# A fused cross-attention and mixture-of-experts kernel: new order of heads, router work and transition, 16-bit one-hots, folds on VectorE in the first group, ring of eight gated results

## The diff under test

- The one-hots are laid out with the choice as the innermost index, and both sides of the comparison are 16-bit: `expert_no` and `rank_no` (new constants) against `e6` (the expert number, `epart` divided by 4096) and `rank6`. The table's matmuls then read `rank_hot` and `token_hot` with a stride of six elements. `decode` has one instruction more and runs at the start of the next group.
- The folds of chunks 0 to 3 (group 0) are made by VectorE, the others by GpSimd as before.
- The transposes and copies of q, the copies of `o`, the router work (`x2`, `stats2`, `norm2`, `scale2`, transposes, softmax, scores) are put at other heads, most of them one earlier; the q transposes come later (heads 7, 11 and 14 in place of 4, 8 and 12).
- The transition holds 6 shared items in place of 11. Only the first three go by Tanh and GpSimd (`he_pool`); the other three go by Silu and VectorE, with the Silu table loaded ahead of item 3. The order of steps on all engines is new: `scale2` of the last group stands right behind the first `hidden` of GpSimd, transposes and logits come earlier.
- `F_LAST` is 8 in place of 5, so that 18 shared items (16 before) lie between the experts.
- The ring `ye` has 8 buffers in place of 4.

```diff
-YE_R = 4
+YE_R = 8
+FOLD_BY_DVE = (0, 1, 2, 3)
-F_FIRST = 11
-F_LAST = 5
+F_FIRST = 6
+F_TANH = 3
+F_LAST = 8
...
-        iota_r = sb("iota_r", [P, CAP])
+        rank_no = sb("rank_no", [P, CAP, TOPK], F16)
+        expert_no = sb("expert_no", [P, E, TOPK], F16)
...
-        rank6 = sb("rank6", [P, GB, TOPK])
-        e_hot = sb("e_hot", [P, 2, TOPK, E], F16)
-        token_hot = sb("token_hot", [P, 2, TOPK, E], F16)
-        rank_hot = sb("rank_hot", [P, 2, TOPK, CAP], F16)
+        e6 = sb("e6", [P, GB, TOPK], F16)
+        rank6 = sb("rank6", [P, GB, TOPK], F16)
+        e_hot = sb("e_hot", [P, 2, E, TOPK], F16)
+        token_hot = sb("token_hot", [P, 2, E, TOPK], F16)
+        rank_hot = sb("rank_hot", [P, 2, CAP, TOPK], F16)
...
 # GpSimd
-                if n % CH == CH - 1 and n >= 2 * CH - 1:
+                if n % CH == CH - 1 and n >= 2 * CH - 1 and n // CH - 1 not in FOLD_BY_DVE:
                     half(n // CH - 1)
...
-                if n % H == 11 and n > H:
+                if n % H == 10 and n > H:
                     scale2(n // H - 1)
             hidden(0)
+            scale2(GROUPS - 1)
             hidden(1)
             hidden(2)
-            scale2(GROUPS - 1)
-            for i in (3, 4, 5, 6):
-                hidden(i)
-            hidden(7)
-            hidden(8)
-            hidden(9)
-            hidden(10)
...
 # VectorE
+                dve.tensor_scalar(e6[:, :, :], kbig[:, :, :], -BIG, 1.0 / STEP, ALU.add, ALU.mult).then_inc(decoded, 1)
...
-                dve.tensor_tensor(e_hot[:, t % 2, :, :], iota_c[:, :].unsqueeze(1).to_broadcast([P, TOPK, E]),
-                                  epart[:, j, :].unsqueeze(2).to_broadcast([P, TOPK, E]),
-                                  ALU.is_equal).then_inc(ehot_ready, 1)
+                dve.tensor_tensor(e_hot[:, t % 2, :, :], expert_no[:, :, :],
+                                  e6[:, j, :].unsqueeze(1).to_broadcast([P, E, TOPK]), ALU.is_equal
+                                  ).then_inc(ehot_ready, 1)
...
-                dve.tensor_tensor(rank_hot[:, t % 2, :, :], iota_r[:, :].unsqueeze(1).to_broadcast([P, TOPK, CAP]),
-                                  rank6[:, j, :].unsqueeze(2).to_broadcast([P, TOPK, CAP]), ALU.is_equal
+                dve.tensor_tensor(rank_hot[:, t % 2, :, :], rank_no[:, :, :],
+                                  rank6[:, j, :].unsqueeze(1).to_broadcast([P, CAP, TOPK]), ALU.is_equal
                                   ).then_inc(rhot_ready, 1)
+
+            def fold(c):
+                dve.wait_ge(y_used, CH * (c + 1))
+                part = prod_flat[:, (c % 2) * CH * LA * PAIRS:(c % 2 + 1) * CH * LA * PAIRS]
+                n = CH * LA * PAIRS // 2
+                dve.tensor_tensor(part[:, 0:n], part[:, 0:n], part[:, n:2 * n], ALU.add).then_inc(dve_half, 1)
...
 # VectorE, transition
+            decode(g - 1)
+            onehots(t - 4)
             gated_first(0)
-            onehots(t - 4)
             onehots(t - 3)
             for j in range(GB):
                 x2(t + j)
                 stats2(t + j)
             moments2(g)
             gated_first(1)
+            onehots(t - 2)
             finish(0)
-            onehots(t - 2)
+            onehots(t - 1)
             gated_first(2)
             finish(1)
-            onehots(t - 1)
-            gated_first(3)
             largest(g)
-            finish(2)
             best(g)
             choose(g)
-            gated_first(4)
-            finish(3)
+            hidden(3)
+            finish(2)
             keys_of(g)
             decode(g)
             onehots(t)
-            gated_first(5)
...
             onehots(t + 1)
             onehots(t + 2)
             onehots(t + 3)
-            gated_first(8)
-            finish(7)
+            hidden(4)
+            finish(3)
             dve.wait_ge(table_done, B)
...
 # TensorE
-                    last = pe.matmul(TABLE, lhsT=rank_hot[:, t % 2, k, :], rhs=token_hot[:, t % 2, k, :],
+                    last = pe.matmul(TABLE, lhsT=rank_hot[:, t % 2, :, k], rhs=token_hot[:, t % 2, :, k],
...
-                if n in (4, 8, 12):
-                    transpose_q(n // 4)
+                if n in (7, 11, 14):
+                    transpose_q((n - 4) // 3)
...
 # TensorE, transition: new order
+            up(0); sum_over_i(CHUNKS - 1); table(t - 4); hidden_in(0); transpose_o(g); up(1); down(0); table(t - 3)
+            up(2); hidden_in(1); transpose_xf(g, 0); transpose_xf(g, 1); table(t - 2); down(1); table(t - 1)
+            logits(g); hidden_in(2); down(2); up(3); up(4); ranks(g); hidden_in(3); down(3)
+            table(t); table(t + 1); table(t + 2); table(t + 3); up(5); hidden_in(4); down(4)
+            for i in range(5, F_FIRST):
+                if i + 1 < F_FIRST:
+                    up(i + 1)
+                hidden_in(i)
+                down(i)
```

More of the change, by code:

```diff
@@ L190, in build @@
             "ln1_stat", "ln1_aggr", "ln1_var", "ln1_rstd", "ln1_scale", "xn_ready", "q_transposed", "q_ready")]
-        kv_ready, conv_done, y_used, pool_half, osum_done, o_ready, o_tr = [sem(n) for n in (
-            "kv_ready", "conv_done", "y_used", "pool_half", "osum_done", "o_ready", "o_transposed")]
+        kv_ready, conv_done, y_used, pool_half, dve_half, osum_done, o_ready, o_tr = [sem(n) for n in (
+            "kv_ready", "conv_done", "y_used", "pool_half", "dve_half", "osum_done", "o_ready", "o_transposed")]
         x2_done, ln2_stat, ln2_aggr, ln2_var, ln2_rstd, ln2_scale, xf_ready = [sem(n) for n in (
@@ L212, in adds_before, with folds_before @@
             return sum(sum_of(d) == i for d in range(e))
+        def folds_before(c, by_dve):
+            return sum((d in FOLD_BY_DVE) == by_dve for d in range(c))
         def wait_he(eng, n):
             if n > 0:
-                eng.wait_ge(he_pool, min(n, F_FIRST))
-            if n > F_FIRST:
-                eng.wait_ge(he_ready, n - F_FIRST)
+                eng.wait_ge(he_pool, min(n, F_TANH))
+            if n > F_TANH:
+                eng.wait_ge(he_ready, n - F_TANH)
         block = stack.enter_context(nc.Block())
@@ L299, in more_constants @@
                                    base=1 - P, pattern=[[0, P]], channel_multiplier=1).then_inc(s_setup, 1)
-                for to, step, first, lane in ((iota_c, -int(STEP), E * int(STEP), 0), (iota_r, 1, 0, 0),
+                for to, step, first in ((rank_no, 1, 0), (expert_no, -1, E)):
+                    pool.iota(to[:, :, :], pattern=[[step, to.shape[1]], [0, TOPK]], base=first, channel_multiplier=0,
+                              allow_small_or_imprecise_dtypes=True).then_inc(s_setup, 1)
+                for to, step, first, lane in ((iota_c, -int(STEP), E * int(STEP), 0),
                                              (tokval, P, 1, 1), (spare, 0, TOKENS + 1, 1)):
@@ L499, in keys_of @@
                 if g:
-                    dve.wait_ge(decoded, 3 * g)
+                    dve.wait_ge(decoded, 4 * g)
                 for j in range(GB):
@@ L510, in decode @@
                 dve.tensor_scalar(kbig[:, :, :], keys[:, :, 0:TOPK], BIG, None, ALU.add).then_inc(decoded, 1)
-                dve.wait_ge(decoded, 3 * g + 1)
+                dve.wait_ge(decoded, 4 * g + 1)
                 dve.tensor_scalar(epart[:, :, :], kbig[:, :, :], -BIG, None, ALU.add).then_inc(decoded, 1)
-                dve.wait_ge(decoded, 3 * g + 2)
+                dve.tensor_scalar(e6[:, :, :], kbig[:, :, :], -BIG, 1.0 / STEP, ALU.add, ALU.mult).then_inc(decoded, 1)
+                dve.wait_ge(decoded, 4 * g + 2)
@@ L524, in onehots, with rank_onehot @@
+            def rank_onehot(t):
+                g, j = divmod(t, GB)
+                dve.wait_ge(decoded, 4 * g + 4)
                 if t >= 2:
                     dve.wait_ge(table_done, t - 1)
-                dve.tensor_tensor(rank_hot[:, t % 2, :, :], iota_r[:, :].unsqueeze(1).to_broadcast([P, TOPK, CAP]),
-                                  rank6[:, j, :].unsqueeze(2).to_broadcast([P, TOPK, CAP]), ALU.is_equal
+                dve.tensor_tensor(rank_hot[:, t % 2, :, :], rank_no[:, :, :],
+                                  rank6[:, j, :].unsqueeze(1).to_broadcast([P, CAP, TOPK]), ALU.is_equal
@@ L528, in onehots @@
                                   ).then_inc(rhot_ready, 1)
+            def onehots(t):
+                expert_onehot(t)
+                rank_onehot(t)
+            def fold(c):
[3 more added lines that the diff above has]
+                dve.tensor_tensor(part[:, 0:n], part[:, 0:n], part[:, n:2 * n], ALU.add).then_inc(dve_half, 1)
             def gated_first(i):
@@ L572, in between @@
                 if g >= 2 and d < 4:
+                    if d == 0:
+                        decode(g - 2)
                     onehots(t - GB + d)
+                if d in (3, 4):
+                    x2(t + 2 * (d - 3))
+                    x2(t + 2 * (d - 3) + 1)
                 if d in (4, 5):
[L575 to L579, removed]
```

(120 more changed lines are left out.)

9 lines of the change are left out of this document (2 added, 7 removed).

## The computation

```python
# x: (16, 128, 256); k = v = ctx, q = layernorm(x); 16 heads of 8 channels
kv = einsum('bhil,bhjl->bijhl', k, v)
y  = causal_conv(kv, ssm_kernel)                     # by FFT over 512 points
out = einsum('bijhl,bhil->bjhl', y + kv * D, q)
x = x + out

xf = layernorm(x).reshape(2048, 256)
scores = softmax(xf @ gate_w.T)                      # 64 experts
gate_vals, idx = top_k(scores, 6)
# position of each (token, choice) within its expert, by a cumulative count
buf[expert, position] = token                        # 64 x 128 slots
xe = xf_padded[buf]
h  = silu(xe @ w1[e].T) * (xe @ w3[e].T)             # 176 hidden
ye = h @ w2[e].T
routed = sum over the six choices of gate * ye[expert, position]
z = (silu(xf @ sw1.T) * (xf @ sw3.T)) @ sw2.T        # shared network, 352 hidden
x = x + routed + z
```

## Where the time went without the edit

| what | value |
|---|---|
| time, median of 3 runs | 460.66 us (459.79 to 460.77) |
| time of the profiled execution | 459.03 us |
| span of the profiled execution | 457.2 us |
| mean granted TensorE clock | 0.937 of full speed |
| TensorE busy (matmul) | 381.7 us, 83% of the span |
| VectorE busy | 208.3 us, 46% |
| ScalarE busy | 131.4 us, 29% |
| GpSimd busy | 289.8 us, 63% |
| TensorE busy in the window 150 to 180 us | 24.62 of 30 us |
| TensorE busy in the window 180 to 195 us | 11.10 of 15 us |
| TensorE busy in the window 240 to 360 us | 112.81 of 120 us |
| TensorE busy in the window 420 to 457.2 us | 17.51 of 37.2 us |

### One profiled run, no edit

How to read it: one execution, slowest core, us unless ns; L and a number is a source line. 1 busy time by engine, 2 the same in 40 slices (tenths; PEclk the granted TensorE clock), 3 DMA queues, 4 the chain that set the end, 5 groups by cost and what they waited for, 6 DMA issues and landing times.

```text
span 457.2 us, 6504 instructions
## 1 busy us (share of the span) xinstructions
PE 381.7 (83%) x1888; PEld 296.8 (65%) x1888; DVE 208.3 (46%) x643; ACT 131.4 (29%) x398; POOL 289.8 (63%) x318
## 2 busy tenths in 40 slices
PE   1569989699789969686999989999998898999920
PEld 0558878598688846453777667666765676777720
DVE  5644476984984872551232232232322232323354
ACT  2135014104113324233333233223333222333200
POOL 6759987669758120116576777778777687887510
PEclk9969999889979996997999999999999999999975
DMA  8999971000100100102699999999989987555479
GB/s 294 374 386 302 286 201 58 1 1 1 58 1 0 60 1 1 57 1 79 161 267 279 268 235 244 234 247 263 254 234 267 254 215 172 89 93 85 57 219 344
DMA packets 45362, 75.97 MB, mean 166 GB/s; under 512 B 4912, under 2 KB 27952, under 8 KB 45200
## 3 DMA queue, kind: packets, MB, share of 16 engines
q1 hardware_dynamic: 33040, 56.68, 38.5%
q0 software_dynamic: 12288, 18.88, 22.9%
HBM read 57.81 MB, written 17.73 MB: 165 GB/s over the span
## 4 chain that ended last, share of the span: by engine, by line
DMA 25%; PE 14%; POOL 8%; issue 8%; DVE 2%; ACT 1%; SPq 0%; DVEq 0%; POOLq 0%; ACTq 0%
DMA routed_sum<-prod,slot_token 18%; PE bank L943 7%; DMA qT<-token_rows,slot_token 6%; PE bank L966 5%; POOL qT L374 4%; POOL routed_sum L384 4%; DMA kv<-routed_sum 1%; DVE prod L553 1%; PE bank L953 1%; PE bank L976 1%; SPq L269 0%; DVE kv L671 0%; ACT xn L752 0%; PE bank L924 0%; ACT token_hot L731 0%
## 5 line engine op out<-in xcount | busy, mean ns | idle before, releaser
L384 POOL DMA_INDIRECT routed_sum<-prod,slot_token x64 | 101.5, 1585 | 41.9 <-DVE prod L553 22.2
L943 PE MATMUL bank<-w_sb,xn 128*128 128x352 f32 x256 | 88.6, 469 | 0.3 <-DVE he L542 0.3
L553 DVE TENSOR_SCALAR prod<-bank,qT 128x256 f32<-128x256 f32 x64 | 31.0, 484 | 108.8 <-DMA routed_sum<-prod,slot_token 88.3
L374 POOL DMA_INDIRECT qT<-token_rows,slot_token x64 | 67.9, 1061 | 19.7 <-issue 14.5
L318 POOL TENSOR_TENSOR kv<-kT 128x256 f32<-128x256 f32 (+1 forms) x128 | 64.4, 532 | 23.5 <-PE bank L855 23.5
L428 DVE TENSOR_TENSOR prod<-bank,qT 128x128 f32<-128x128 f32 (+1 forms) x192 | 51.5, 325 | 36.1 <-PE bank L855 35.7
L746 ACT ACTIVATE ge<-bank 128x176 f32<-128x176 f32 x85 | 27.0, 318 | 139.0 <-PE bank L943 139.0
L966 PE MATMUL bank<-wb_sb,xn 96*128 96x256 f32 x256 | 65.9, 379 | 0.0
L943 PEld LDWEIGHTS bank<-w_sb,xn 128*128 128x128 f32 x256 | 49.5, 194 | 18.5 <-issue 1.5
L542 DVE TENSOR_TENSOR he<-ge,bank 128x176 f32<-128x176 f32 x85 | 28.4, 334 | 49.9 <-ACT ge L746 49.4
L966 PEld LDWEIGHTS bank<-wb_sb,xn 96*128 96x128 f32 x256 | 43.5, 190 | 3.5
(11 more groups left out here) (99 smaller groups left out, 498.4 us busy)
## 6 DMA issues: line engine op xcount, KB each, us to landing
w_sb<-in_wa SPq DMA_DIRECT2D x64, 352.0 KB, 5.3
wb_sb<-in_wb SPq DMA_DIRECT2D x64, 192.0 KB, 5.5
routed_sum<-blank SPq DMA_DIRECT2D x2, 2176.0 KB, 20.3
token_rows<-rows SPq DMA_DIRECT2D x16, 160.0 KB, 1.9
T<-in_taps SPq DMA_DIRECT2D x4, 512.0 KB, 7.0
T<-routed_sum SPq DMA_DIRECT2D x4, 512.0 KB, 5.1
X<-in_x SPq DMA_DIRECT2D x1, 1536.0 KB, 12.4
kT<-in_ctx SPq DMA_DIRECT2D x1, 1536.0 KB, 15.4
```

The costliest lines, as they stand in the source:

```text
L374: pool.indirect_dma_start(out=xe[:, s, :], out_offset=None, in_=xf_dram, in_offset=bass.IndirectOffsetOnAxis(ap=slot_token[:, e:e + 1], ax ...
L384: pool.indirect_dma_start(out=acc_dram[i], out_offset=bass.IndirectOffsetOnAxis(ap=slot_token[:, e:e + 1], axis=0), in_=ye[:, e % YE_R, :] ...
L553: dve.tensor_scalar(ye[:, e % YE_R, :], YE(i)[:, 0:L], xe[:, e % XR, L + e:L + e + 1], None, ALU.mult).then_inc(ye_ready, 1)
L943: last = pe.matmul(HH[i % 2][:, 0:2 * FI], lhsT=xeT[:, e % 2, k, :] if routed else xfT(e // 2, k), rhs=w_sb[:, e % WR, k * 2 * FI:(k + 1) ...
```

## A guess before measuring

The prediction took the last group's router chain to bound the transition and TensorE (94% busy) the expert stage. Terms: 460.7 - 6.5 - 10 + 4.5 + 3 - 4 - 4 = 443.7 us; predicted 443.5, range 432 to 454 us.

## Measured

Run time went down by 6.6%.

| what | before | after |
|---|---|---|
| time, median of 4 runs | 460.23 us (458.18 to 460.77) | 429.58 us (426.65 to 431.94) |
| ratio after to before | | 0.9339, 95% interval 0.9268 to 0.9409 |
| profiled execution, its span | 459.03, 457.2 us | 428.32, 426.4 us |
| mean granted TensorE clock | 0.937 | 0.966 |
| last ranks of the head loop (of group 2) begin on TensorE | 153.36 us | 139.81 us |

The change is 30.7 us faster.

What follows compares the result with a forecast made beforehand.

Steps and rivals of the forecast that it cites:

- The transition: Between head loop and first gather: GpSimd's queue before the first gather gives 6.5 us, the router chain 10 us less.
- its 10 us: Last group's chain from `rows` to `slot_token`, 31.5 us: half the items gone, earlier logits, cheaper one-hots give 10 us less.
- The logits: Last group's router chain: they come late before; coming earlier was part of the estimated 10 us less.
- the moved items: Shared items taken from the transition: five come back later, each at 2.27 us of TensorE.
- The two items between the experts: Expert stage: two moved shared items lie between the experts and cost TensorE time, +4.5 us.
- The three items at the end: Behind the last expert: 6.8 us more TensorE work, hidden only in part under last adds and reading back, +3 us.
- The ring: Expert stage: eight buffers let VectorE and so TensorE run further ahead of the adds, 4 us less waiting for gathered rows.
- The head loop: Head loop: later q transposes, earlier router steps and less folding on GpSimd give 4 us.
- The wait for the normed input: Head loop, before the q transposes: TensorE waits 17.4 us, 9.6 of it at the start, where nothing changes.

## Looking back

### Why the prediction missed: right direction and right transition, too small a sum

The prediction was 443.5 us (432 to 454); measured were 429.58 us, against 460.23 before. The main cause of the gain is the transition: with the old one put back alone the kernel took 447.48 us, 17.9 us of the 30.7. The rest lies almost wholly in the head loop. With the q transposes put back alone it took 434.65 us (5.1), with 32-bit one-hots 433.8 us (4.2), with all folds on GpSimd 431.5 us (1.9, within the spread). The four sum to 29.1 us. That they come so close is in part luck: the ranges of these last three overlap that of the changed kernel (426.65 to 431.94 us). The profile with the old q transposes shows 3.8 us of delay at the end of group 1, and 3.6 us more at a lower clock in groups 2 and 3.

**The transition (16.5 us forecast; 17.1 by the traces, 17.9 by the run with the old one).** The main mechanism was right, not each of its parts. GpSimd no longer stands in line behind shared items when `slot_token` is ready: the gap to the first gather fell from 6.5 to 1.2 us. From the last ranks of the head loop to `slot_token` it took 48.4 us before and 36.6 after. Of these 11.7 us, 5.0 lie before `rows` (16.9 to 11.9 us: `scale2` no longer behind GpSimd's products), and 7.3 between the rank product `Z` and `slot_token` (13.6 to 6.2 us: four one-hots in a row, no shared items between them). The forecast looked for its 10 us behind `rows`, where the chain gave 6.8 (31.5 to 24.7 us). The logits, which were to come earlier, gave nothing: from `rows` to `top` it takes 10.4 us in place of 9.0.

**What the shorter chain is worth.** The prediction priced the shorter chain and the moved items apart. They belong together: with 11 items again ahead of the first expert, but in the new order, the kernel had the short chain (37.4 us to the first gather) and took 442.55 us, only 4.9 us less than with the old transition. The other 13.0 us came from taking five items out of the way of the first add.

**The two items between the experts (+4.5 us forecast, nothing measured).** The prediction took TensorE, 94% busy, for the bound of the expert stage. From first to last add it took 214.4 us before, 212.6 after, 213.9 and 213.0 in the two kernels with 16 items between, and 212.6 with a ring of four. Two items more or less, 4.5 us of TensorE, don't show. TensorE's idle time in this stretch fell, from 10.3 to 7.4 us. So the premise that TensorE bounds the expert stage was wrong, though at 205 of 212.6 us busy it has little left to give. GpSimd's own instructions fill most of the stretch: 64 adds of 1.585 us, 56 gathers of 1.06 us and some 120 gaps of 0.30 us are 197 of 212.6 us. That GpSimd sets this pace fits every run, but is argued and not shown: no run shortened its instructions. A rival is untested, the transfers themselves. Between 240 and 360 us the DMA engines' busy share was 0.96 before and 0.92 after, with the same weights and rows to move in every kernel, and after the change GpSimd waited 14.7 us for earlier adds to land.

**The three items at the end (+3 us forecast, +2.7 measured)** between the last add and the end. Right.

**The ring (-4 us forecast, nothing measured).** With the ring of four put back alone the kernel took 429.35 us, the same as with eight. VectorE's waits for a free buffer are 76 us with four and 4 us with eight, and none of it was on the path. TensorE's waits for gathered rows did fall (11.6 to 6.6 us), but they were 4.5 us with the ring of four too. This gain that wasn't there and the price of the two items that wasn't there cancel to 0.5 us in the sum; that is luck.

**The head loop (-4 us forecast, -13.6 measured): this is the step that failed.** The term was mis-sized: later q transposes, earlier router steps and less folding on GpSimd were to give 4 us together. By head 6 the loop was 6.6 us ahead, and groups 2 and 3 took 6.8 us less.

- The wait for the normed input. The prediction read 17.4 us in all, 9.6 of them at the start, and took a part of the rest. The second wait was one block of 7.5 us in front of the transposes at head 4, and moving them to head 7 took all of it away. With them back at their old heads the sum at head 6 came 5.0 us later again (30.5 against 25.5 us). The second part of `x` had landed by 16.5 us; its norm waited for GpSimd, whose step stood behind the first fold and began at 24.9 us. These are TensorE's rows of before:

```profile
19.00 0.49 PE L855 MATMUL bank<-kv,T 128*128 128x192 f32 x2
27.00 2.71 PE L839 MATMUL bank<-ident,xn 128*128 128x128 f32 x8 [7.52 <-ACT xn L681]
```

- The one-hots and the clock. The prediction counted the one-hots in the transition, where they are worth 1 us, and put no term for groups 2 and 3 or for the clock. There they cost more: four heads in a row, each with 0.55 + 0.95 us on VectorE beside the head's own 0.81 us, and TensorE waited for them and for the copy of `o`, which ScalarE made behind `token_hot`. It waited 2.70 us for `o`, and then its granted clock was 0.50 from 127.4 to 132.9 us. After the change the eight transposes take 1.09 us there. Of the 6.8 us, 5.2 are TensorE's busy time at a higher clock (0.91 to 1.00) and 1.6 its idle time:

```profile
123.34 0.34 PE L924 MATMUL bank<-token_hot,rank_hot 128*128 128x64 f16 x6 [1.65 <-DVE rank_hot L526]
...
127.47 1.97 PE L879 MATMUL bank<-ident,o 128*128 128x128 f32 x8 [2.70 <-ACT o L695]
...
129.57 0.99 PE L853 MATMUL bank<-kv,T 128*128 128x192 f32 x2
```

```profile
113.59 1.09 PE L886 MATMUL bank<-ident,o 128*128 128x128 f32 x8 [0.17 <-ACT o L709]
```

The head loop accounts for 9.6 of the 13.9 us between forecast and result. The rest are small parts: 2.3 us from first to last add (0.5 longer forecast, 1.8 shorter measured), 1.1 from first gather to first add, 0.6 in the transition and 0.3 at the end.

What stays open: how much of the 6.8 us in groups 2 and 3 is the shorter comparison, how much the new order and how much the chance of the clock. The kernel with 32-bit one-hots gives back 4.5 us of it in its profile, at a clock of 0.93. But the changed kernel's own code for these groups took 3.7 us more, at a clock of 0.95, in the profile of the kernel with a ring of four. No run had the old order with short comparisons.

### What to carry to other kernels

Ask what sets the pace of the last long stage, and when its first repeating instruction can start (here GpSimd's first add). Filler work in front of that instant costs its full latency (3.0 us per item here); two items behind it were free here, where TensorE still had idle time. Read waits one by one and not as totals: a single wait of 7.5 us can go away as a whole when its consumer is moved behind the instant at which its data is ready, and the chain of releasers says which engine makes it late. A large total of waits on an engine that does not set the pace (76 us for the ring) is no forecast of a gain, and a busy share of 94% is no proof of a bound.

### What the runs showed of the hardware

**One and the same code ran groups 2 and 3 at two speeds.** The head loop is the same in the changed kernel, in the one with a ring of four and in the one with eleven items ahead of the first expert. Windows of those groups with a ring of four, then with eleven items:

```profile
71.67:143.69 72.02, 63.00 (x381) 57.59 (x381) 54.07 (x201) 19.02 (x52) 50.11 (x70) 0.95 0.05 17
```

```profile
72.58:141.43 68.85, 59.84 (x382) 55.18 (x381) 54.07 (x201) 19.01 (x52) 50.11 (x70) 1.00 0.05 16
```

At a granted clock of 1.00 they take 68.3 to 68.9 us in four profiles, at 0.95 72.0 us in two (the ring of four, and the old q transposes). In both the waits are nearly the same: TensorE's idle time is 9.0 us at either clock with the ring of four and with eleven items. The fall follows an idle stretch, but not each time: behind the same wait for a fold the eight matmuls of a sum took 1.99 us after the change and 3.43 us in the kernel with the old q transposes. A stretch at the lower level (1.2 in place of 2.4 GHz) adds to what an idle gap costs. First the row of the changed kernel, then that of the kernel with the old q transposes:

```profile
94.49 1.99 PE L873 MATMUL bank<-prod,ident 128*128 128x256 f32 x8 [2.56 <-POOL prod L338]
```

```profile
98.25 3.43 PE L873 MATMUL bank<-prod,ident 128*128 128x256 f32 x8 [2.55 <-POOL prod L338]
```

**16-bit comparisons.** The comparison of 384 elements took 0.36 us in place of 0.55, of 768 elements 0.55 in place of 0.95. The Trainium skill, "VectorE: DVE Perf Modes", section "The perf-mode tier table", gives `tensor_tensor` on bf16, a 16-bit type, twice its rate on fp32; the fp16 traces agree in direction, with less than twice for these sizes (0.95 to 0.55 us is 1.7).

**A comparison behind a fold waited for it.** In both groups (2 and 3) the last `rank_hot` took 2.71 us in place of 0.55; it started behind a fold on GpSimd and ended just after it:

```profile
115.81 2.40 POOL L338 TENSOR_TENSOR prod<-prod 128x1024 f32<-128x1024 f32 x1 [1.22 <-DVE prod L432]
...
115.92 2.71 DVE L535 TENSOR_TENSOR rank_hot<-rank_no,rank 128x768 f16<-128x768 f16 x1
```

The Trainium skill, "SBUF — State Buffer", section "Who interferes with whom", says that a VectorE instruction with two SBUF inputs contends with a GpSimd instruction that reads SBUF, and that the later one is fully blocked. By that rule, the trace agrees: 118.2 us is the end of the fold, 118.6 that of the comparison.

**Strided reads by TensorE.** With the choice innermost, the table's matmuls read both operands at a stride of 12 bytes. Their median rose from 193 to 270 ns and that of their weight loads from 98 to 125 ns; with the old layout put back they were 193 and 98 ns again. A table of six such matmuls, which overlap, took 0.70 us in place of 0.34, and TensorE's busy time for all 96 rose from 6.6 to 11.3 us, half of it in the head loop and half in the transition. As layout and 16-bit comparison were undone together (4.2 us more), the shorter comparisons gave more than this cost, as far as those 4.2 us are sure.
